# A stored order of work for all five engines, a smaller table of expert tiles, and no filler matmuls

### Which function is being tuned?

```python
# layer 0
out = einsum('bes,st->bet', x, Wr + Wc) + bias        # mixing with decay matrices
scores = where(causal, qh @ kh.T * inv_sqrt_d, min)   # attention on a context of 64 rows
out = softmax(scores) @ vh @ Wout.T
expert_idx = argmax(x @ router_w)                     # 8 experts, one for each row
h = silu(xe @ gate_w[e]) * (xe @ up_w[e]); out += h @ down_w[e]
out += silu(x @ shared_gate_w) * (x @ shared_up_w) @ shared_down_w
# layer 1
qv = l2n(fft(q)) * cumsum(l2n(fft(kv)))               # spectral attention
out = attention over latent keys, 16 heads of 128, with rope
out = ffn with ternary weights (groups of 64), 1024 hidden
```

### What does the change do?

Every part's order now comes from a table in the source, `RANKS`: two letters for each part make a number, and `lay` runs once with these numbers as urgency. Most assumed lengths are changed, and a kind of engine `WIRE` is added, on which loads and stores take turns in the order in which they are ready, with 2.05 us of latency behind each (before, each had a fixed latency and none shared anything). The assumed lengths enter only the scheduler. `keep_warm` is gone, and its matmuls with it. `tb_tile` computes one tile on each partition with 8 columns, in place of all 23 tiles on each partition with 184 columns; SP and PE read a tile's numbers from partition n.

```diff
+RANKS = (
...
-    EDGE = {"PE": 20, "ACT": 8, "DVE": 8, "POOL": 10, "SP": 0, "AIR": 0}
+    EDGE = {"PE": 36, "ACT": 18, "DVE": 16, "POOL": 10, "SP": 0, "AIR": 0, "WIRE": 205}
...
-    def settle(self, n_banks, passes, seed):
...
+    def given(self, n_banks, ranks):
+
+        letters = [chr(c) for c in range(35, 127) if c != 92]
+        digit = {c: n for n, c in enumerate(letters)}
+        pairs = zip(ranks[0::2], ranks[1::2])
+        return self.lay(n_banks, {k: digit[a] * len(letters) + digit[b] for k, (a, b) in zip(self.parts, pairs)})
...
-    def as_late(self, then):
...
-                    some.append((t if e == "AIR" else max(t, free[e]), urgency[k], k))
+                    some.append((t if e == "AIR" else max(t, free[e]), t if e == "WIRE" else urgency[k], k))
...
-    def chain(name, u, g, after, rank, pe=48, hi=60, lo=68, lo_on="DVE"):
+    def chain(name, u, g, after, rank, pe=44, hi=53, lo=60, lo_on="DVE"):
...
-        p.add("in_" + kind, 0, i, "AIR", {"h": 630, "f": 360}.get(kind, 450), [("ld_" + kind, 0, i)])
+        p.add("in_" + kind, 0, i, "WIRE", {"h": 275, "f": 100}.get(kind, 200), [("ld_" + kind, 0, i)])
...
-    p.add("tb_tile", 0, 0, "DVE", 421, [("tb_cnt", 0, 0), ("in_tab", 0, 0)], 6)
+    p.add("tb_tile", 0, 0, "DVE", 220, [("tb_cnt", 0, 0), ("in_tab", 0, 0)], 6)
...
-    p.settle(8, 11, 63)
-    p.keep_warm(80, 0.7, 900)
+    p.given(8, RANKS)
...
-    k.tile_rows = sb("tile_rows", [1, NT], I32)[:]
-    k.tile_exp = sb("tile_exp", [1, NT], I32)[:]
+    k.tile_rows = sb("tile_rows", [P, 1], I32)[:]
+    k.tile_exp = sb("tile_exp", [P, 1], I32)[:]
...
-        row = nc.sync.value_load(k.tile_rows[0:1, n:n + 1], min_val=0, max_val=NE * REGION - P)
+        row = nc.sync.value_load(k.tile_rows[n:n + 1, 0:1], min_val=0, max_val=NE * REGION - P)
...
-        dve.step(V.tensor_tensor(past, kc["tile_no"], each(tab.ends), ALU.is_ge))
+        dve.step(V.tensor_scalar(past, tab.ends, kc["tile_no"], None, ALU.is_le))
         V.tensor_reduce(ex, past, AX.X, ALU.add)
-        V.tensor_scalar(mine, past[:, :, NE - 1], -1.0, 1.0, ALU.mult, ALU.add)
-        dve.step(V.tensor_tensor(tmp, past, each(tab.nt), ALU.mult))
+        V.tensor_scalar(mine, past[:, NE - 1:NE], -1.0, 1.0, ALU.mult, ALU.add)
+        dve.step(V.tensor_tensor(tmp, past, tab.nt, ALU.mult))
         V.tensor_scalar(ex, ex, float(NE - 1), None, ALU.min)
         dve.step(V.tensor_reduce(first, tmp, AX.X, ALU.add))
-        dve.step(V.tensor_tensor(tmp, kc["expert_no"], ex.unsqueeze(2).broadcast_to([P, NT, NE]), ALU.is_equal))
-        V.tensor_tensor(first, kc["tile_no"][:, :, 0], first, ALU.subtract)
-        dve.step(V.tensor_tensor(tmp, tmp, each(tab.cnt), ALU.mult))
-        dve.step(V.tensor_tensor(first, first, mine, ALU.mult))
-        V.tensor_scalar(mine, ex, float(REGION), float(P), ALU.mult, ALU.add)
+        dve.step(V.scalar_tensor_tensor(tmp, kc["expert_no"], ex, tab.cnt, ALU.is_equal, ALU.mult))
+        V.tensor_tensor(first, kc["tile_no"], first, ALU.subtract)
         dve.step(V.tensor_reduce(cap, tmp, AX.X, ALU.add))
-        dve.step(V.tensor_scalar(cap, cap, float(-P), None, ALU.add))
+        V.tensor_tensor(first, first, mine, ALU.mult)
+        dve.step(V.tensor_scalar(tab.base, ex, float(REGION), float(P), ALU.mult, ALU.add))
+        V.tensor_scalar(cap, cap, float(-P), None, ALU.add)
         dve.step(V.tensor_scalar(first, first, float(P), None, ALU.mult))
         dve.step(V.tensor_tensor(first, first, cap, ALU.min))
-        dve.step(V.tensor_tensor(first, first, mine, ALU.add))
-        V.tensor_copy(k.tile_rows, first[0:1, :])
-        V.tensor_copy(k.tile_exp, ex[0:1, :]).then_inc(says("tb_tile"), 1)
+        dve.step(V.tensor_tensor(first, first, tab.base, ALU.add))
+        V.tensor_copy(k.tile_rows, first)
+        V.tensor_copy(k.tile_exp, ex).then_inc(says("tb_tile"), 1)
```

More of the change, by code:

```diff
@@ L388, in lay_plan @@
             unread = early if i >= KEPT else []
[L389 to L392, removed]
+            p.add("eg_hi", 0, i, "ACT", 95, landed + unread, rank)
+            p.add("eg_lo", 0, i, "POOL", 210, [("eg_hi", 0, i)], rank)
+            p.add("ed_hi", 0, i, "ACT", 52, landed + unread, rank)
+            p.add("ed_lo", 0, i, "DVE", 64, [("ed_hi", 0, i), ("eg_lo", 0, i)] + over, rank)
         elif kind == "w":
             for m in range(3):
-                p.add("ps_hi", 0, m, "ACT", (21, 105, 62)[m], landed, rank)
-                p.add("ps_lo", 0, m, "DVE", (17, 122, 70)[m], [("ps_hi", 0, m)], rank)
+                p.add("ps_hi", 0, m, "ACT", (100, 52, 16)[m], landed, rank)
+                p.add("ps_lo", 0, m, "DVE", (119, 60, 8)[m], [("ps_hi", 0, m)], rank)
         elif kind == "d":
             for m in range(2):
-                chain("pd", 0, m, landed, rank, pe=185)
+                chain("pd", 0, m, landed, rank, pe=176)
         elif kind == "b":
-            chain("pb", 0, 0, landed, rank, pe=180)
+            chain("pb", 0, 0, landed, rank, pe=173)
         elif kind == "h":
-            p.add("hm", 0, i, "PE", 50, landed + ([("hc", 0, i - 1)] if i else []), rank, 1, ("hm_c", 0, i))
+            p.add("hm", 0, i, "PE", 56, landed + ([("hc", 0, i - 1)] if i else []), rank, 1, ("hm_c", 0, i))
             p.add("hm_c", 0, i, "ACT", 38, [("hm", 0, i)], rank)
@@ L439, in lay_plan @@
[L439 to L444, removed]
+            p.add("ld", u, 0, "ACT" if u < QUEUED else "SP", 48 if u < QUEUED else 37, [(("ld_keys", "ld", "ld_cross", "ld_const", "ld")[u], (0, 0, 0, 0, 3)[u], 0)], -9.5 + 0.01 * u)
@@ new lines, in lay_plan @@
+        p.add("in", u, 0, "WIRE", 67, [("ld", u, 0)])
+        p.add("ctx_hi", u, 0, "ACT", 20, [("in_ctx", u, 0) if u >= FIRST else ("in_keys", 0, 0), old("pv", 3)], k)
+        p.add("ctx_lo", u, 0, "DVE", 20, [("ctx_hi", u, 0)], k)
+        p.add("kv", u, 0, "PE", 61, [("ctx_lo", u, 0), ("pt_lo", 0, 2), ("in_id", 0, 0)], k, 1, ("kv_vlo", u, 0))
+        p.add("kv_khi", u, 0, "ACT", 17, [("kv", u, 0), old("sh_h", 1)], k)
+        p.add("kv_klo", u, 0, "DVE", 20, [("kv_khi", u, 0)], k)
+        p.add("kv_bd", u, 0, "POOL", 153, [("kv_klo", u, 0)], k)
@@ L447, in lay_plan @@
         chain("turn", u, 1, [("ln_x", u, 0)], k)
-        chain("q", u, 0, [("turn_lo", u, 1), ("pt_lo", 0, 0), old("proj", 2)], k, pe=136)
-        p.add("max", u, 0, "PE", 100, [("q_lo", u, 0), ("kv_bd", u, 0), ("in_const", 0, 0)], k, 4, [("max_v", u, g) for g in range(4)])
+        chain("q", u, 0, [("turn_lo", u, 1), ("pt_lo", 0, 0), old("proj", 2)], k, pe=131)
+        p.add("max", u, 0, "PE", 88, [("q_lo", u, 0), ("kv_bd", u, 0), ("in_const", 0, 0)], k, 4, [("max_v", u, g) for g in range(4)])
@@ L450, in lay_plan @@
         for g in range(4):
-            p.add("max_v", u, g, "DVE", 69, [("max", u, 0), old("rk_slot")], k)
-        p.add("mt", u, 0, "PE", 34, [("max_v", u, g) for g in range(4)], k, 1, ("mt_c", u, 0))
-        p.add("mt_c", u, 0, "ACT", 36, [("mt", u, 0)], k)
-        p.add("sc", u, 0, "PE", 198, [("mt_c", u, 0), ("kv_vlo", u, 0)], k, 4, [("ex_f", u, g) for g in range(4)])
+            p.add("max_v", u, g, "DVE", 60, [("max", u, 0), old("rk_slot")], k)
+        p.add("mt", u, 0, "PE", 22, [("max_v", u, g) for g in range(4)], k, 1, ("mt_c", u, 0))
@@ L455, in lay_plan @@
+        p.add("mt_c", u, 0, "ACT", 26, [("mt", u, 0)], k)
+        p.add("sc", u, 0, "PE", 204, [("mt_c", u, 0), ("kv_vlo", u, 0)], k, 4, [("ex_f", u, g) for g in range(4)])
         for g in range(4):
             two = ("pv", u, g - 2) if g > 1 else None
-            p.add("ex_h", u, g, "ACT", 60, [("sc", u, 0), two], k)
-            p.add("ex_f", u, g, "ACT", 60, [("ex_h", u, g), ("ex_l", u, g - 1) if g else old("in_sent")], k)
+            p.add("ex_h", u, g, "ACT", 49, [("sc", u, 0), two], k)
+            p.add("ex_f", u, g, "ACT", 49, [("ex_h", u, g), ("ex_l", u, g - 1) if g else old("in_sent")], k)
@@ L470, in lay_plan @@
[L470 to L471 removed]
+        p.add("rt", u, 0, "PE", 29, [("turn_lo", u, 2), ("ps_lo", 0, 0)], k - 0.5, 1, ("rt_hot", u, 0))
+        p.add("rt_top", u, 0, "DVE", 8, [("rt", u, 0)], k - 0.5)
+        p.add("rt_gate", u, 0, "ACT", 15, [("rt_top", u, 0)], k - 0.5)
         p.add("rt_hot", u, 0, "DVE", 77, [("rt_top", u, 0), old("rk")], k - 0.5)
@@ L481, in lay_plan @@
         for m in range(C):
[L482 removed]
+            p.add("sh", u, m, "PE", 132, [("turn_lo", u, 2), ("ps_lo", 0, 1)], late, 1, ("sh_h", u, m))
             p.add("sh_t", u, m, "ACT", 38, [("sh", u, m), ("sh_h", u, m - 1) if m else None], late)
[L484 removed]
+            p.add("sh_h", u, m, "DVE", 79, [("sh_t", u, m)], late)
         p.add("hs_hi", u, 0, "ACT", 63, [("sh_h", u, 1)], late)
[L486 to L490 removed]
+        p.add("hs_lo", u, 0, "POOL", 115, [("hs_hi", u, 0)], late)
+        p.add("proj", u, 2, "PE", 133, [("hs_lo", u, 0), ("ps_lo", 0, 2)], late, 1, ("res", u, 2))
+        p.add("res", u, 2, "DVE", 60, [("proj", u, 2)], late)
+        p.add("st_mid", u, 0, "SP", 40, [("res", u, 2)], late)
```

(72 more changed lines are left out.)

175 lines of the change are left out of this document (88 added, 87 removed).

### What does the profiler show before the change?

One profiled execution on the slowest core, in us unless ns is written; L12 is line 12 of the kernel. 1 busy time (PEld: TensorE's weight loads), 2 busy tenths in 40 slices (PEclk: granted clock), 3 DMA queues, 4 the chain that ended last, 5 costly groups with the idle time before them and its releaser, 6 DMA issues.

```text
span 633.4 us, 14254 instructions
## 1 busy us (share of the span) xinstructions
PE 560.4 (88%) x5321; PEld 437.1 (69%) x5321; DVE 477.7 (75%) x1267; ACT 372.8 (59%) x783; POOL 389.6 (62%) x467
## 2 busy tenths in 40 slices
PE   2988989897897889978787999999998989999995
PEld 1757878775664655554365888886886768889985
DVE  4897877896898745538896987686898698676675
ACT  4767676686643544436455565756665765465663
POOL 3778545598971300069999865575768553326696
PEclk9999989998998999998998999999999999999999
DMA  9321214025255232393000000112002100000001
GB/s 338 128 92 47 95 41 142 35 102 157 88 185 162 87 137 91 113 252 62 1 28 3 2 1 2 34 18 51 2 1 51 39 15 1 2 1 2 1 3 67
DMA packets 23696, 42.37 MB, mean 67 GB/s; under 512 B 3834, under 2 KB 18172, under 8 KB 23612
## 3 DMA queue, kind: packets, MB, share of 16 engines
q1 hardware_dynamic: 19900, 35.74, 17.2%
q0 software_dynamic: 3072, 4.20, 3.2%
q10 hardware_dynamic: 656, 1.52, 0.7%
HBM read 32.15 MB, written 10.35 MB: 67 GB/s over the span
## 4 chain that ended last, share of the span: by engine, by line
PE 53%; DVE 15%; POOL 10%; ACT 6%; issue 5%; DMA 2%; SPq 0%; POOLq 0%; DVEq 0%
PE bank L1069 9%; PE bank L1070 8%; PE bank L1071 8%; PE bank L1454 7%; PE bank L1076 5%; PE bank L1211 4%; DVE first L1921 2%; DVE first L1760 2%; DMA wide<-in_fold 1%; DVE stats L1853 1%; POOL first L2219 1%; DVE wide L1760 1%; PE bank L1132 1%; ACT first L1579 1%; PE bank L1281 1%
## 5 line engine op out<-in xcount | busy, mean ns | idle before, releaser
L1760 DVE TENSOR_TENSOR first<-bank,first 128x512 f16<-128x512 f32 (+2 forms) x127 | 69.6, 566 | 12.9 <-ACT first L1626 4.0
L2219 POOL TENSOR_TENSOR first<-first 128x512 f16<-128x512 f32 x44 | 53.9, 1228 | 26.4 <-ACT first L1647 21.6
L1069 PE MATMUL bank<-wide,first 128*128 (+4 forms) x199 | 54.7, 285 | 17.2 <-DVE wide L1760 7.7
L1076 PE MATMUL bank<-c_first,first 128*128 128x128 f32 (+1 forms) x318 | 53.3, 283 | 7.2 <-ACT first L1579 2.1
L1070 PE MATMUL bank<-wide,first 128*128 (+4 forms) x199 | 54.7, 284 | 0.0
L1071 PE MATMUL bank<-wide,first 128*128 (+4 forms) x199 | 54.0, 284 | 0.0
L1076 PEld LDWEIGHTS bank<-c_first,first 128*128 128x128 f32 (+1 forms) x318 | 36.1, 141 | 16.6 <-ACT first L1579 3.9
L2242 POOL DMA_INDIRECT wide<-made_rows,made_at x8 | 13.2, 1644 | 52.8 <-DMA made_rows<-first 51.0
L1069 PEld LDWEIGHTS bank<-wide,first 128*128 128x128 f16 (+1 forms) x199 | 19.8, 101 | 28.1 <-issue 18.8
L2197 POOL TENSOR_TENSOR first<-first,minus_half 128x2 f32<-128x2 f32 x30 | 23.4, 781 | 23.5 <-DVE first L1859 23.3
L1639 ACT ACTIVATE first<-bank 128x512 f16<-128x512 f32 x44 | 26.3, 597 | 17.6 <-PE bank L1281 9.7
(11 more groups left out here) (466 smaller groups left out, 2093.7 us busy)
## 6 DMA issues: line engine op xcount, KB each, us to landing
wide<-in_fold SPq DMA_DIRECT2D x8, 992.0 KB
wide<-in_expert SPq DMA_DIRECT2D x8, 768.0 KB
wide<-in_ternary SPq DMA_DIRECT2D x8, 384.0 KB
first<-sent_rows SPq DMA_DIRECT2D x20, 128.0 KB, 2.1
made_rows<-first SPq DMA_DIRECT2D x20, 128.0 KB, 1.8
x_mid<-first SPq DMA_DIRECT2D x7, 256.0 KB, 2.3
first<-in_x SPq DMA_DIRECT2D x4, 256.0 KB, 2.8
wide<-x_mid SPq DMA_DIRECT2D x4, 256.0 KB, 2.9
```

The source lines that it names most:

```text
L1069: mm(o, lhs[0], rhs[0], start=start, stop=False)
L1076: last = nc.tensor.transpose(view[0:m, c0:c0 + n], src, kc["identity" if dt == F32 else "identity_bf"][0:n, 0:n])
L1760: return V.tensor_tensor(lo, whole, hi, ALU.subtract)
L2219: G.tensor_tensor(B.pl[r], B.pf, B.ph[r], ALU.subtract).then_inc(says("ex_l"), 1)
```

### How long did it take before?

| | before |
|---|---|
| median of 3 runs | 633.05 us |
| the profiled execution's own time | 634.75 us |
| its span | 633.4 us |
| PE busy | 560.4 us (88%), 5321 matmuls |
| DVE busy | 477.7 us (75%), 1267 instructions |
| ACT busy | 372.8 us (59%), 783 |
| POOL busy | 389.6 us (62%), 467 |
| mean granted clock of PE | 0.982 |
| share of PE in the chain that ended last | 53% |
| share of DVE, POOL, ACT in it | 15%, 10%, 6% |
| data moved by DMA | 42.37 MB, mean 67 GB/s |

### What was expected?

TensorE was taken to bound the kernel, busy 560.4 us, with its order in each engine's queue deciding the rest. The sum was 633 - 11 - 2 + 2 = 622 us, range 608 to 636.

### Faster or slower?

Faster: a run takes 3.5% less time than it did.

The changed kernel takes 612.35 us (median of 4 runs, 610.82 to 613.97) against 634.21 us (631.97 to 636.67): the ratio is 0.9654, 95% interval 0.9614 to 0.9695. It is 3.5% faster, 22 us.

The account below looks back on a forecast made before the run.

Parts of the forecast that it names:

- The order: Across the kernel, a new greedy order closes 11 us of the about 102 us of holes in TensorE's real work.
- the two stretches that were called closed to reordering: Holes an order can't move: 280 to 320 us, POOL busy 37.8 of 40 us, and the load at the start.
- The table of tiles: On VectorE, 183.02 to 189.12 us: 8 columns in place of 184 save 0.8 to 3 us, taken as 2.
- the 2.24 us operation: One VectorE operation of 184 columns in the tile table; the saving reaches 3 us if its time doesn't return.
- The fillers: Matmuls of ones, 29.4 us in TensorE's holes: removal gives little back directly, and a lower clock costs 2 us.
- The clock: TensorE's granted clock may fall where fillers stood; a fifth of 19.7 us in 280 to 320 us costs 4 us.
- The forecast's hint that the loss is partly hidden behind GpSimd: In 280 to 320 us, the 4 us clock cost is partly hidden behind POOL; 2 us taken over the span.
- The rival: Order fits its model, not the chip; unseen waits and halved clock give about 645 us; chance of slower 0.17.

Follow-up runs that it names:

- the further search: The changed kernel with only its table of ranks replaced, found by 1.8 million further trials under the same lengths, no fillers: 613.94 us, ratio 0.9674.
- the order searched over shaken lengths: Ranks from 0.6 million trials, each judged by mean plan end over the given lengths and two sets shaken by 4%: 619.45 us, ratio 0.9778.

### Why was the prediction right, and where its sum was short?

The forecast was 622 us, range 608 to 636, faster with a chance of 0.72. It came out at 612.35 us, in the range and on the right side, with a gain of 22 us where 11 were forecast. The main cause of the gain is the new order of the engines' work, which closed holes between TensorE's matmuls: with the fillers (matmuls of ones) absent from both kernels and the old table of tiles in both, the old order takes 639.31 us and the new one 615.66. TensorE's idle time, fillers counted as idle, fell from 102 to 78 us, while its real work stayed at 531 to 532 us. Step by step from 634.06 us: fillers out +5.3, new order -23.6, small table -3.3, which gives 612.4; the forecast had +2, -11 and -2.

**The order (forecast 11 us gained) was the step that was mis-sized.** It measured 23.6 us. The 11 us were a judgement, because the trace gives the holes but not how many can be closed; that the range held the result owes something to its width. The gain splits in two. The plan is the scheduler's simulation of the engines, from an assumed length for each piece of work. The old procedure run on the re-measured lengths gave 629.97 us, about 6 us under the 636 of the old order with the small table and no fillers (639.3 less 3.5 for the table, not run itself). The stored order gave the other 17.6 us. A search of 1.9 million trials on the old lengths ended at 631.96 us, about 4 under the 636.

**Of the two stretches that were called closed to reordering, one was.** The forecast named the start of layer 1, where GpSimd is busy 37.8 of 40 us, and the load at the start of the kernel as out of an order's reach. The first held: in the 46 us behind the first gather of layer 1, with GpSimd busy for 43 of them, TensorE's holes were 23.3 us before and 22.8 after. The second did not: in the first 40 us of the kernel they fell from 19.2 to 13.2 us, a quarter of the 24 us that were closed. In all, 18 of the 24 us were closed before the first gather of layer 1 and 5 between it and the first output, in the part where GpSimd no longer fills the time. There 100 more real matmuls were done than before (987 against 887 between the two marks), which are missing from the next stretch; so the lead over the kernel before falls from 13.2 to 8.4 us between these marks and comes back after them.

**The table of tiles (forecast 2 us gained) measured about 3.** Putting the old table back into the changed kernel cost 3.3 us (615.66), and the small table alone in the kernel before gained 4.0 us (631.18 against 635.18), by medians; both intervals are wide enough to hold 2 us. The forecast asked whether the 2.24 us operation would return. It did in part: the first operation on 8 columns took 1.41 us, and the table went from 6.1 to 3.7 us.

**The fillers (forecast 2 us lost) were right in sign, and the size depends on the order.** In the old order, taking them out cost 5.3 us (639.31 against 634.06). In the new order, putting them back gave 0.8 us (611.93 against 612.69 in five rounds), which the spread of the runs doesn't separate from nothing. The clock fell as forecast: 0.90 between 280 and 320 us in place of 0.96, and 0.50 between 270 and 280. In the new order that cost nothing that could be measured. With longer fillers the clock stayed at 1.00 from 260 to 290 us and the kernel took 612.6 us, as without them. TensorE's wait there, 8.6 us up to 272.15 us, ended with a GpSimd instruction, and GpSimd was over 90% busy from 270 us. The forecast's hint that the loss is partly hidden behind GpSimd understated it in this order.

**The rival (645 us, an order that fits its plan and not the chip) didn't happen to this order, but it is real.** Under the re-measured lengths the plan said 591.2 us and the chip 612.35, much the same distance as for the old procedure's order (609.4 and 629.97). Two further searches show the other side: plan ends of 583.0 and 589.7 us came out at 613.9 and 619.45. Part of the first one's loss is seen in the trace of one of its two slower runs (616.56 us; the two others took about 611). The load of the first expert rows waits 7.9 us in its queue, against 1.8 in the changed kernel, for rows still being sent; TensorE waits 2.7 us for it, and then runs 10 us at a clock of 0.74, which the plan doesn't know. Why the change's own order, also from a search, is not so optimistic stays open: nothing here shows how its ranks were chosen.

### What carries over to other kernels?

When engines run fixed programs laid out from a plan, measure the durations again before searching: here a search on stale lengths brought about 4 us, and the stored order, laid out on re-measured ones, some 18 over the old procedure. That is one search against one order whose search isn't known, and which may have been picked by its time on the chip. Among the seven plans timed here, differences of 15 us or more in the plan's end always had the right sign, but 14 us in the plan once gave 4 on the chip. Time any finer step on the chip, since two orders with plans 1.5 and 8 us better were 7 us slower and no faster. Before paying for TensorE's clock with filler matmuls, look at which engine sets the time behind the hole: they gave 5 us in one order and nothing measurable in another, where GpSimd was over 90% busy behind the longest hole.

### What did the runs show of the hardware?

A tiny VectorE operation can take as long as a GpSimd one beside it. The first operation of the new table, 128x8 numbers, took 1.41 us (177.95 to 179.36), while its neighbours took 0.15. GpSimd's timeline in the same kernel:

```profile
178.16 1.16 POOL L2308 TENSOR_TENSOR first<-first 128x512 f16<-128x512 f32 x1
```

It runs from 178.16 to 179.32, and the VectorE operation ends 0.04 us later. In the kernel before, the operation of 2.24 us (184.59 to 186.83) lies over this one, which ends at 186.60:

```profile
184.95 1.65 POOL L2260 TENSOR_TENSOR wide<-wide 128x768 bf16<-128x768 bf16 x1
```

In the further search it is another operation of the small table, on 128x1 numbers, that is long beside the same GpSimd instruction, and again they end together:

```profile
178.04 1.85 DVE L2037 TENSOR_TENSOR fifth<-fifth 128x1 f32<-128x1 f32 x1
```
```profile
178.70 1.17 POOL L2308 TENSOR_TENSOR first<-first 128x512 f16<-128x512 f32 x1
```

In the order searched over shaken lengths no such GpSimd instruction lies beside the table. There its longest operation took 0.23 us and the whole table 2.5 us (181.93 to 184.41). The Trainium skill (SBUF — State Buffer, Who interferes with whom) says that VectorE and GpSimd share a pair of ports that one of them holds for a whole instruction; the traces agree in that the VectorE operation ends 0.02 to 0.23 us behind GpSimd's. Why its record begins 0.2 to 0.7 us before GpSimd's does isn't shown. By an estimate from these rows (1.41 less 0.15), 1.3 of the table's 3.7 us is a wait for GpSimd, and an order decides who meets whom.

The granted clock was raised from 0.72, 0.50 and 0.93 to 1.00 in the three windows of 10 us from 260 to 290 us, without a measurable effect on the time of the kernel (612.35 and 612.6 us).
